# One-hot matrices built one per quad of work, and the twelve small tables joined into one array

### What does this kernel compute?

```python
e = jnp.stack([tbl_0[ids[:, 0]], ..., tbl_39[ids[:, 39]]], axis=1)
vi = e[:, _I_IDX, :]
vj = e[:, _J_IDX, :]
z = jnp.einsum('bke,kef,bkf->bk', vi, W, vj)
h = jnp.concatenate([z, dense_ctx], axis=1)
h = jnp.maximum(h @ W_top1 + b_top1, 0.0)
h = jnp.maximum(h @ W_top2 + b_top2, 0.0)
y = h @ W_top3
```

### What was edited?

Three things change. `BUILD_QUADS` is computed backwards so that each one-hot matrix is made at least one quad ahead of the following one where its slot is free, which puts one after each quad over a run of quads. The twelve hot tables come from one array, `hot_tables`, laid out in the host's code with 125 rows of partitions; each chunk's four tables are one transfer in place of four. ScalarE's queue keeps chunk 0 alone; chunk 2 moves from ScalarE's queue to SyncE's, behind the first piece of `w_int`. At the start, VectorE splits the table of chunk 2 ahead of one-hot matrix 16 and no longer ahead of matrix 12.

```diff
--- before.py
+++ after.py
@@ -269,8 +269,13 @@
     assert quad_of(("turn", _n)) < _g * N_QUADS + FIRST_QUADS[_c]
 HOT_QUADS = [quad_of(step) for step in HOT_STEPS]
 
-BUILD_QUADS = [max(HOT_QUADS[n] - 2, HOT_QUADS[n - OH_SLOTS] if n >= OH_SLOTS else -1, -1)
-               for n in range(len(HOT_STEPS))]
+
+BUILD_QUADS = [0] * len(HOT_STEPS)
+for _n in reversed(range(len(HOT_STEPS))):
+    _ahead = HOT_QUADS[_n] - 2
+    if _n + 1 < len(HOT_STEPS):
+        _ahead = min(_ahead, BUILD_QUADS[_n + 1] - 1)
+    BUILD_QUADS[_n] = max(_ahead, HOT_QUADS[_n - OH_SLOTS] if _n >= OH_SLOTS else -1, -1)
 
 
 USES = []
@@ -300,7 +305,7 @@
     return use("hot", HOT_LIST.index((g, c))) if c < HOT[g] else use("turn", GATHER_LIST.index((g, c)))
 
 
-def dlrm_kernel(nc, tables, ids, ids_hot, ids_first, ids_half, dense_t, w_int, w1, b1, w2, b2, w3, out):
+def dlrm_kernel(nc, tables, hot_tables, ids, ids_hot, ids_first, ids_half, dense_t, w_int, w1, b1, w2, b2, w3, out):
     with ExitStack() as ctx:
         def sb(name, shape, dt=F32):
             return ctx.enter_context(nc.sbuf_tensor(name, shape, dt))
@@ -427,11 +432,8 @@
                              ids_half[h:h + 1, :].to_broadcast([HOT_P, FPC * B])).then_inc(s_idh[h % IDH_SLOTS], 16)
 
             def table(c):
-                for f in range(FPC):
-                    at = stage_at + table_at(c, f) * E
-                    sp.dma_start(z_flat[:HOT_P, at:at + SLICES[FPC * c + f] * E],
-                                 tables[ORDER[FPC * c + f]].rearrange("(p k) e -> p (k e)", p=HOT_P),
-                                 ).then_inc(s_tab[c], 16)
+                sp.dma_start(words(stage_at, c), hot_tables[:, table_at(c, 0) * E:table_at(c + 1, 0) * E]).then_inc(
+                    s_tab[c], 16)
 
             def w_piece(i):
                 cols = slice(W_PIECES[i] * P, W_PIECES[i + 1] * P)
@@ -451,6 +453,8 @@
             table(1)
             sp.dma_start(ids_hot_sb[:], ids_hot).then_inc(s_hot_ids, 16)
             w_piece(0)
+            for c in range(2, HOT_CHUNKS):
+                table(c)
             w_piece(1)
             sp.wait_ge(s_half, 1)
             sp.dma_start(ids_half.rearrange("h (r c) -> (h r) c", r=8), ids_half_sb[:]).then_inc(s_scratch, 16)
@@ -534,7 +538,7 @@
                     act.copy(y_sb[:], shared_ps[0:1, :]).then_inc(s_drained, 1)
 
             def first_parts(c):
-                act.wait_ge(s_tab[c], 16 * FPC)
+                act.wait_ge(s_tab[c], 16)
                 act.copy(parts(c, 0), upper_halves(stage_at, c)).then_inc(s_parts, 1)
                 act.wait_ge(s_left, c + 1)
                 act.copy(parts(c, 1), upper_halves(left_at, c)).then_inc(s_parts, 1)
@@ -546,12 +550,7 @@
                     act.copy(z_t[:, z_slot(g, TILE_ENDS.index(q)), :], z_ps[:]).then_inc(s_z_out, 1)
 
             act.dma_start(first_ids, ids_first).then_inc(s_first_ids, 16)
-            for c in range(HOT_CHUNKS):
-                for f in range(FPC if c != 1 else 0):
-                    at = stage_at + table_at(c, f) * E
-                    act.dma_start(z_flat[:HOT_P, at:at + SLICES[FPC * c + f] * E],
-                                  tables[ORDER[FPC * c + f]].rearrange("(p k) e -> p (k e)", p=HOT_P),
-                                  ).then_inc(s_tab[c], 16)
+            act.dma_start(words(stage_at, 0), hot_tables[:, 0:table_at(1, 0) * E]).then_inc(s_tab[0], 16)
             act.wait_ge(s_ones, FPC)
             act.copy(warm[:], ones[:, 0:1])
             act.wait_ge(s_first_ids, 16)
@@ -628,20 +627,24 @@
                                       row_no[:HOT_P, at:at + 1], None, ALU.is_equal).then_inc(s_hot, 1)
 
             def last_parts(c):
-                dve.wait_ge(s_tab[c], 16 * FPC)
+                dve.wait_ge(s_tab[c], 16)
                 dve.tensor_tensor(words(left_at, c), words(stage_at, c), upper_halves(stage_at, c),
                                   ALU.subtract).then_inc(s_left, 1)
                 dve.wait_ge(s_left, c + 1)
                 dve.tensor_tensor(parts(c, 2), words(left_at, c), upper_halves(left_at, c),
                                   ALU.subtract).then_inc(s_lo, 1)
 
-            early = [n for n in range(len(HOT_STEPS)) if BUILD_QUADS[n] == -1]
-            for c in range(HOT_CHUNKS):
-                last_parts(c)
-                for n in early[c * OH_SLOTS:(c + 1) * OH_SLOTS]:
+
+            for n in range(len(HOT_STEPS)):
+                if n == 0:
+                    last_parts(0)
+                if n == OH_SLOTS:
+                    last_parts(1)
+                if n == slice_no(2, 0):
+                    for c in range(2, HOT_CHUNKS):
+                        last_parts(c)
+                if BUILD_QUADS[n] == -1:
                     build(n)
-            for n in early[HOT_CHUNKS * OH_SLOTS:]:
-                build(n)
             for n in range(ALL_QUADS):
                 g, q = divmod(n, N_QUADS)
                 for c in range(CHUNKS):
@@ -893,6 +896,7 @@
             len(GATHER_LIST), ROW_TILES, P, FPC).transpose(2, 0, 3, 1).reshape(P, -1),
         "ids_hot": np.stack([x["ids"][g * B:(g + 1) * B, fields(c)].T for g, c in HOT_LIST]).reshape(
             IDS_ROWS, IDS_COLS),
+        "hot_tables": np.concatenate([x[f"tbl_{f}"].reshape(HOT_P, -1) for f in ORDER[:FPC * HOT_CHUNKS]], axis=1),
         "ids_first": x["ids"][:B, ORDER[:FIRST_IDS]].T,
         "dense_t": x["dense_ctx"].T,
         "w_int": w,
@@ -902,7 +906,7 @@
         "b2": x["b_top2"].reshape(H2 // P, P).T,
         "w3": x["W_top3"].reshape(H2 // P, P).T,
     }
-    for f in range(FIELDS):
+    for f in ORDER[FPC * min(HOT):]:
         arrays[f"tbl_{f}"] = x[f"tbl_{f}"]
     arrays = {k: np.ascontiguousarray(v) for k, v in arrays.items()}
 
@@ -911,7 +915,8 @@
           for k, a in arrays.items()}
     ids_half = nc.dram_tensor("ids_half", (len(HOT_LIST), FPC * B), FP16).ap()
     y = nc.dram_tensor("y", (GROUPS, B), F32, kind="ExternalOutput").ap()
-    dlrm_kernel(nc, [ap[f"tbl_{f}"] for f in range(FIELDS)], ap["ids"], ap["ids_hot"], ap["ids_first"], ids_half, ap["dense_t"], ap["w_int"],
+    tables = {f: ap[f"tbl_{f}"] for f in ORDER[FPC * min(HOT):]}
+    dlrm_kernel(nc, tables, ap["hot_tables"], ap["ids"], ap["ids_hot"], ap["ids_first"], ids_half, ap["dense_t"], ap["w_int"],
                 ap["w1"], ap["b1"], ap["w2"], ap["b2"], ap["w3"], y)
     r = run_bass_kernel_spmd(nc, [arrays], core_ids=[0])
     return r.results[0]["y"].reshape(BATCH, 1)
```

### Where does the old version spend its time?

The page is one execution under the profiler, slowest core; times in us unless marked ns, Lnnn a source line. Parts: engine busy times, 40 slices in busy tenths (PEclk is TensorE's granted clock), DMA queues, the critical chain, the costliest instruction groups (busy, mean ns, idle before and its releaser), DMA issues. The chain is left out here.

```text
span 698.1 us, 12165 instructions
## 1 busy us (share of the span) xinstructions
PE 651.0 (93%) x5310; PEld 203.0 (29%) x5310; DVE 550.4 (79%) x552; ACT 72.0 (10%) x111; POOL 433.2 (62%) x456
## 2 busy tenths in 40 slices
PE   5888887998999999999899999999899999999998
PEld 3322222222233322332223233332223332223223
DVE  2979898999967989778976979877986677777771
ACT  3310000100000100010010101001001011011003
POOL 6777777777777777777777777777777760000000
PEclk9999999999999999999999999999999999999999
DMA  4482200210211202111111120001111100000000
GB/s 139 117 253 67 44 14 13 44 15 14 43 16 15 44 13 41 17 14 14 25 33 17 16 43 13 14 14 14 15 14 16 15 12 1 1 2 1 0 2 0
DMA packets 19209, 21.01 MB, mean 30 GB/s; under 512 B 7946, under 2 KB 17062, under 8 KB 18900
## 3 DMA queue, kind: packets, MB, share of 16 engines
q0 software_dynamic: 14336, 7.37, 8.9%
q1 hardware_dynamic: 3764, 11.79, 5.1%
q10 hardware_dynamic: 1056, 1.07, 0.5%
HBM read 20.14 MB, written 0.06 MB: 29 GB/s over the span
## 5 line engine op out<-in xcount | busy, mean ns | idle before, releaser
L656 DVE TENSOR_TENSOR prod<-u_ps,e_t 128x1024 f32<-128x1024 f32 x400 | 470.9, 1219 | 117.7 <-PE u_ps L771 77.4
L499 POOL DMA_INDIRECT rows<-tbl,ids_sb x448 | 432.3, 965 | 138.3 <-issue 135.9
L771 PE MATMUL u_ps<-e_t,w_sb 32*128 32x512 f32 x1440 | 206.3, 642 | 29.6 <-DVE prod L656 28.4
L783 PE MATMUL z_ps<-prod,ones 128*32 128x512 f32 x1600 | 197.4, 600 | 0.0
L771 PEld LDWEIGHTS u_ps<-e_t,w_sb 32*128 32x128 f32 x1440 | 57.1, 183 | 152.9 <-DVE prod L656 90.5
L690 PE MATMUL shared_ps<-z_t,w_sb 128*128 128x512 f32 x210 | 100.7, 612 | 0.0
L783 PEld LDWEIGHTS z_ps<-prod,ones 128*32 128x32 f32 x1600 | 39.9, 109 | 142.5 <-issue 71.4
L712 PE MATMUL shared_ps<-onehot,tab 125*32 125x512 bf16 x1176 | 76.7, 389 | 3.4 <-DVE onehot L626 2.7
L626 DVE TENSOR_SCALAR onehot<-idh,row_no 125x2048 bf16<-125x2048 f16 (+2 forms) x136 | 75.2, 612 | 0.0
L690 PEld LDWEIGHTS shared_ps<-z_t,w_sb 128*128 128x128 f32 x210 | 36.7, 189 | 61.1 <-issue 48.2
L712 PEld LDWEIGHTS shared_ps<-onehot,tab 125*32 125x32 bf16 x1176 | 29.9, 98 | 59.3 <-issue 24.2
(11 more groups left out here) (39 smaller groups left out, 79.8 us busy)
## 6 DMA issues: line engine op xcount, KB each, us to landing
rows<-tbl,ids_sb POOLq DMA_INDIRECT x448, 2.4
idh<-ids_half SPq DMA_DIRECT2D x10, 500.0 KB
w_sb<-w SPq DMA_DIRECT2D x1, 1792.0 KB
w_sb<-w_int SPq DMA_DIRECT2D x1, 1152.0 KB, 10.3
w_sb<-w_int SPq DMA_DIRECT2D x1, 896.0 KB, 9.2
z_t<-tbl ACTq DMA_DIRECT2D x7, 125.0 KB
w_sb<-w_int SPq DMA_DIRECT2D x1, 640.0 KB, 7.9
w_sb<-w SPq DMA_DIRECT2D x1, 512.0 KB
```

Of the source, the lines that this page charges most:

```text
L499: pool.indirect_dma_start(out=rows[:, slot, t * FPC + f, :], out_offset=None, in_=tables[ORDER[FPC * c + f]], in_offset=bass.IndirectOffse ...
L656: dve.tensor_tensor(prod[:, n % PROD_SLOTS, 2 * half:2 * half + 2, :], u_ps[:, bank:bank + 2, :], e_i, ALU.mult).then_inc(s_prod, 1)
L771: mm = pe.matmul(u_ps[:, half_banks(n, r), :], w_sb[E * r:E * r + E, q * P:(q + 1) * P], e_t[E * r:E * r + E, e_slot(g, QUADS[q][0]), :], ...
L783: mm = pe.matmul(z_ps[E * unit:E * unit + E, :], ones[:, E - FPC - FPC * pos:2 * E - FPC - FPC * pos], prod[:, n % PROD_SLOTS, unit, :], s ...
```

### How fast was the old version?

| | us |
|---|---|
| median of 3 runs (lowest to highest) | 698.04 (697.39 to 698.62) |
| the profiled execution's own time | 699.9 |
| its span, at a mean granted TensorE clock of 0.995 | 698.1 |
| TensorE (PE) busy, matmuls | 651.0 (93%) |
| VectorE (DVE) busy | 550.4 (79%) |
| GpSimd (POOL) busy, 448 gathers of 0.965 | 433.2 (62%) |
| ScalarE (ACT) busy | 72.0 (10%) |
| TensorE idle, for VectorE's products (L656) | 28.4 |
| TensorE idle, for gathered rows | 3.2 |

### What was predicted before the run?

GpSimd's gathers were to bound the first batch up to 108.9, TensorE the next two batches. Gains of 3 + 2 x 3.0 + 0, minus 2 for other waits, made about -7 us: 691 us, range 686 to 696.

### Faster or slower?

About level: a run takes 0.38% less time than it did.

| | before | changed |
|---|---|---|
| median (lowest to highest), us | 698.31 (697.18 to 699.67) | 695.34 (694.47 to 696.83) |
| ratio, 95% interval | | 0.9962 (0.9947 to 0.9976) |
| profiled execution's own time, us | 699.9 | 695.34 |
| its span, us | 698.1 | 693.6 |

The kernel became 3.0 us faster; 7 were forecast.

A forecast was written before the change was run, and what follows sets the result against it.

The forecast's parts named there:

- start-up term: Start to the step at 108.9: GpSimd's gathers, unchanged in pace, keep that step in place; 0, give or take 1 us.
- The one-hot chain of the start: At the start, fewer ScalarE transfer issues bring the chain about 5 us earlier, but the gain becomes longer waiting for rows.
- Behind that turn the first batch gains 3 us: First batch behind 108.9: about three builds move ahead into the wait, 2 us, plus 1 us of bubbles.
- In the next two batches most of each 5.5 us of waits goes: Second and third batches: TensorE limits, VectorE has slack; 2 us each at least, 4 likely, 3.0 each in the sum.
- The further 2 us that the sum took off for other waits: In the sum of the batch gains: 2 us subtracted because other waits would take part of them.
- The strongest way to the other side: 512 KB transfers delay ids and gathers 3 us, the 108.9 step likewise; builds cost like bursts; about 701 us; slower 0.06.

### Why was the prediction wrong?

The main cause: one-hot matrices made one at a time by VectorE lengthen GpSimd's gathers, and in the first batch (the first 512 samples) TensorE then waits for gathered rows, which takes back most of what the change can give. With bursts kept in the first batch and everything else changed, the kernel took 692.2 us, 5.2 under before, and the change took 695.3, 3.0 under before. With the gathers put some 15 us ahead by leaving twelve of them out, the change was worth 9.6 us (688.1 against 697.7). A turn, below, is TensorE's transposition of a chunk of gathered rows; the waited-for turn is that of the fifth chunk, in the middle of the first batch.

Point by point:

- **The gathers run at their own pace, which the change leaves alone, so the start-up term is 0.** This is the step that failed. A gather that begins 0.2 us behind the start of a lone matrix takes 1.37 us in place of 0.94, while a burst of four cost its neighbours 0.30 us together. Over 45:109 the mean gather went from 956 to 1023 ns. The waited-for turn went from 108.89 to 111.18, a term of +2.3 us. That gathers of the first batch have no slack had been read rightly; that VectorE's work changes their duration stood in the trace of the kernel before (0.94 next to 1.16 and 1.02 beside a burst) and was not used. That the longer gathers come with the schedule is shown by the run with bursts in the first batch, where the mean is 956 ns again. What in the hardware couples them is argued only. The Trainium skill, SBUF — State Buffer, section "SBUF: two separate sides", says that VectorE and GpSimd share one pair of ports under an exclusive lock held for a whole instruction, and that GpSimd can't write the descriptors of its DMAs while a two-port fast mode of VectorE holds it. The trace agrees in two ways: the excess, 0.43 us, is less than one matrix (0.73), and a gather that began at 69.87 ended at 71.03, inside a burst that ran from 69.47 to 72.20, so it isn't locked out for the burst. No row here names the mode in which the matrices are made.
- **The one-hot chain of the start comes about 5 us earlier.** It didn't. ScalarE did come free 7 us earlier (first copy at 3.06, before 10.07), but the first table was used at 13.35 in place of 13.45. In the first 14 us the DMA queues moved 142 GB/s before and 147 after, with 1838 and 1021 packets: fewer and larger packets at nearly the same rate. The outcome, no gain at the end, was as forecast, but by luck: there was no gain for a wait to swallow. With the joined tables and the old schedule the kernel was 0.13% slower (0.03 to 0.24%).
- **Behind that turn the first batch gains 3 us, as three matrices move ahead of it and bubbles go.** Also wrong: it gained 0.4 us (81.71 to 81.32 up to batch 2). By the schedule, 11 matrices are made up to the quad of that turn before the change and 12 after it, so one moved, not three. The burst of three at that quad began at 107.34, inside the wait for rows that ended at 108.89, and so cost TensorE little to begin with:

```profile
107.34 2.08 DVE L626 TENSOR_SCALAR onehot<-idh,row_no 125x2048 bf16<-125x2048 f16 x3
```

  With the gathers put ahead, where no wait hides that burst, the same stretch took 82.2 us with bursts (106.13 to 188.34) and 79.8 with the change (104.54 to 184.34). So 2.4 of the 3 us are there once the rows are.

  The wait for rows had a second price, TensorE's clock, but the kernel before paid it as well. Stretches of before (busy us by engine, then the granted clock), and the multiplication behind the waited-for turn:

```profile
109.00:112.00 3.00, 3.00 (x16) 1.17 (x19) 0.42 (x1) 0.58 (x1) 2.18 (x3) 0.51 0.07 11
112.00:115.00 3.00, 2.56 (x32) 0.70 (x32) 2.64 (x3) 0.00 (x0) 2.39 (x3) 1.00 0.11 16
```

```profile
109.94 2.09 PE L771 MATMUL u_ps<-e_t,w_sb 32*128 32x512 f32 x8
```

  The same of the changed kernel:

```profile
105.00:109.00 4.00, 1.36 (x12) 0.16 (x8) 3.83 (x5) 0.00 (x0) 3.09 (x4) 1.00 0.09 12
109.00:112.00 3.00, 0.82 (x4) 0.71 (x4) 0.00 (x0) 0.00 (x0) 2.39 (x3) 0.72 0.09 11
112.00:115.00 3.00, 3.00 (x14) 0.72 (x16) 0.62 (x1) 0.59 (x1) 2.09 (x4) 0.50 0.08 11
115.00:118.00 3.00, 3.00 (x24) 0.73 (x20) 2.77 (x4) 0.00 (x0) 2.39 (x3) 0.64 0.11 16
```

```profile
112.22 2.09 PE L774 MATMUL u_ps<-e_t,w_sb 32*128 32x512 f32 x8
```

  In both the clock fell to about 0.50, which is 1.2 GHz, and the multiplication took 2.09 us where one at full clock takes 1.14. From the waited-for turn to the next one it took 24.9 us before (108.89 to 133.81) and 25.0 changed (111.18 to 136.19). With the change and the gathers ahead, and no wait, it took 23.4 (104.54 to 127.93). The clock thus cost each of these two executions about 1.5 us and doesn't set them apart.
- **In the next two batches most of each 5.5 us of waits goes, about 3 us each.** Right in mechanism and size: the waits fell to 3.0 and 3.6 us, and the batches became shorter by 3.4 and 3.0. The further 2 us that the sum took off for other waits did not appear here.
- **The strongest way to the other side** named late gathers, but by the larger transfers at the start. The gathers did come late; the transfers were not the reason: with them alone the turn came at 107.24.

The sum in the traces: +2.3 - 0.4 - 3.4 - 3.0 - 0.1 is about -4.5 us, against -7 forecast; the first batch is +1.9 in place of -3. In medians the change gave -3.0, because the traced execution of before was 1.6 us above its median. If the later batches gain in every execution what they gain in the traces, 6.4 us, the first took back about 3.4 of it by the medians; that is an estimate.

### What carries over to other kernels?

Smoothing one engine's bursts moves its work to other moments: look at what each such instruction does to the engine beside it, in its duration as well as in its waits, and multiply by the number of times it will now meet it. In a queue without slack, tenths of a microsecond per instruction set the pace of the whole stage. So spread work only where its neighbour has slack: here after the first batch, while the first keeps its bursts or gets its gathers ahead.

### What did the hardware show that was not expected?

In the changed kernel a wait of 4.82 us for rows cost itself and then left TensorE at a granted clock of 0.50 in 112:115 and 0.64 in 115:118. Before the change, a wait of 2.83 us was followed by 0.51 in 109:112. With the joined tables and the old schedule, one of 2.25 us was followed by a multiplication of 1.14 us, at full clock. A lone one-hot matrix of 0.73 us that starts 0.2 us ahead of a gather lengthens it by 0.43 us, whereas four in a row lengthen two gathers by 0.30 us in all.
